# Head 0's row and exponentials before head 1's row in a graph-attention prologue

### What is the reference?

```python
def _L0_gnn_ref(x, adj, kernels, att_kernels):          # N=4096, DIN=128, F=64, H=2
    conv = jnp.einsum('nd,hdf->hnf', x, kernels)
    a_self = jnp.einsum('hnf,hf->hn', conv, att_kernels[:, :F])
    a_neigh = jnp.einsum('hnf,hf->hn', conv, att_kernels[:, F:])
    scores = jax.nn.elu(a_self[:, :, None] + a_neigh[:, None, :], alpha=1.0)
    mask = jnp.exp(adj * NEG_BIG) * NEG_BIG
    p = jax.nn.softmax(scores + mask[None, :, :], axis=-1)
    out = jnp.einsum('hnm,hmf->hnf', p, conv)
    return out.transpose(1, 0, 2).reshape(N, H * F)
...
x = _layernorm(x + _L0_gnn_ref(x, adj, L0_gnn_kernels, L0_gnn_att_kernels), axis=-1)
x = _layernorm(x + _L1_gnn_ref(x, adj), axis=-1)                            # adj.T @ x over degrees
x = _layernorm(x + _L2_gnn_ref(x, adj, L2_gnn_weight), axis=-1)             # adj @ x, two weights
x = _layernorm(x + _L3_gnn_ref(x, adj, L3_gnn_weight, L3_gnn_self_weight), axis=-1)
```

### Which lines change?

The one signal `guard_ready` is split. VectorE signals `row_ready` when `b_s` is made and again when `e_bias` is made, which it now makes ahead of the two reductions of the guard; ScalarE starts `sc` at the first of these. ScalarE makes head 0's row (its two PSUM banks are now filled first, as banks 0 and 1 and not 6 and 7), then head 0's exponentials of unit 0. Only then it waits for `guard_ready` and makes `eb` and head 1's row, and goes on with head 1's exponential of unit 0. `floor_r` waits for `sc` alone. GpSimd still waits for `eb`.

```diff
@@ -172,7 +172,9 @@
         m4_turned = sem("m4_turned")
         diag_ready = sem("diag_ready")
         top4_ready = sem("top4_ready")
+        row_ready = sem("row_ready")
         guard_ready = sem("guard_ready")
+        sc_ready = sem("sc_ready")
         eb_ready = sem("eb_ready")
         floor_ready = sem("floor_ready")
         ea_c_ready = sem("ea_c_ready")
@@ -443,7 +445,7 @@
 
             def self_terms(r):
 
-                nc.tensor.matmul(ps[:, (6, 7, 0, 1)[r], :], v_wide[:, r // ROUNDS, :],
+                nc.tensor.matmul(ps[:, (0, 1, 6, 7)[r], :], v_wide[:, r // ROUNDS, :],
                                  xT_all[:, r % ROUNDS * GW:(r % ROUNDS + 1) * GW],
                                  start=True, stop=True).then_inc(ea_summed, 1)
 
@@ -674,6 +676,8 @@
                                   for c0, c1 in (((0, GW), (GW, BW)) if h in cuts(n) else ((0, BW),))):
                     if n and c0 == 0:
                         act.wait_ge(raw_made, HEADS * (n - 1) + h + 1)
+                    if n == 0 and h == 1:
+                        second_row()
                     nc.scalar.activation(e_half(h)[:, c0:c1], ea_row[:, b % 2, h, c0:c1], ACT.Exp,
                                          bias=e_bias[:, h, u:u + 1], scale=sc[:, h, u:u + 1]).then_inc(e_made, 1)
 
@@ -712,17 +716,26 @@
                 normalise(att_chain[g], NORM, att_normed, g + 1, att_high, parts_a, g * LT, LT, piece,
                           g % 2 * LT)
 
-            act.wait_ge(guard_ready, 1)
-            nc.scalar.activation(sc[:], b_s, ACT.Exp)
-            nc.scalar.activation(eb[:], b_c, ACT.Exp, bias=guard[:, 4:5]).then_inc(eb_ready, 1)
-            for h in range(HEADS):
+            act.wait_ge(row_ready, 1)
+            nc.scalar.activation(sc[:], b_s, ACT.Exp).then_inc(sc_ready, 1)
+
+            def first_row(h):
+
                 act.wait_ge(ea_summed, ROUNDS * (h + 1))
-                bank = 6 * (1 - h)
-                last = nc.scalar.activation(ea_row[:, 0, h, :],
-                                            ps[:, bank:bank + 2, :].rearrange("p b n -> p (b n)"),
-                                            ACT.Exp, bias=guard[:, h:h + 1])
-            last.then_inc(ea_made, 1)
-            act.wait_ge(eb_ready, 1)
+                bank = 6 * h
+                nc.scalar.activation(ea_row[:, 0, h, :], ps[:, bank:bank + 2, :].rearrange("p b n -> p (b n)"),
+                                     ACT.Exp, bias=guard[:, h:h + 1]).then_inc(ea_made, 1)
+
+            def second_row():
+
+                act.wait_ge(guard_ready, 1)
+                nc.scalar.activation(eb[:], b_c, ACT.Exp, bias=guard[:, 4:5]).then_inc(eb_ready, 1)
+                first_row(1)
+                act.wait_ge(ea_made, 2)
+
+            first_row(0)
+            act.wait_ge(row_ready, 2)
+            act.wait_ge(sc_ready, 1)
             act.wait_ge(ea_made, 1)
 
             for n in range(UNITS):
@@ -882,12 +895,13 @@
                 nc.vector.tensor_scalar(b_c[:, h, :], ab[:, 2 * h + 1, :], top4[:, 2 * h:2 * h + 1], LOWEST,
                                         ALU.add, ALU.max)
             link(nc.vector.tensor_tensor(guard[:, 10:12], tops[:, :, 0], tops[:, :, 1], ALU.add))
-            nc.vector.tensor_scalar(b_s, b_c, 87.0, None, ALU.min)
+            nc.vector.tensor_scalar(b_s, b_c, 87.0, None, ALU.min).then_inc(row_ready, 1)
+            dve.wait_ge(row_ready, 1)
+            nc.vector.tensor_scalar(e_bias[:], b_s, -1.0, -1.0, ALU.mult, ALU.add).then_inc(row_ready, 1)
             link(nc.vector.reduce_max(guard[:, 9:10], guard[:, 10:12], AX.X))
-            nc.vector.tensor_scalar(e_bias[:], b_s, -1.0, -1.0, ALU.mult, ALU.add)
             link(nc.vector.tensor_scalar(guard[:, 6:7], guard[:, 9:10], -TOP, 0.0, ALU.add, ALU.max))
             nc.vector.tensor_scalar(guard[:, 4:5], guard[:, 6:7], -1.0, None, ALU.mult).then_inc(guard_ready, 1)
-            dve.wait_ge(eb_ready, 1)
+            dve.wait_ge(sc_ready, 1)
             nc.vector.reciprocal(floor_r[:], sc[:]).then_inc(floor_ready, 1)
 
             dve.wait_ge(floor_ready, 1)
```

### Where does the old version spend its time?

How to read it: one execution, slowest core, us unless ns; L and a number is a source line. 1 busy time by engine, 2 the same in 40 slices (tenths; PEclk the granted TensorE clock), 3 DMA queues, 4 the chain that set the end, 5 groups by cost and what they waited for, 6 DMA issues and landing times.

```text
span 868.2 us, 12205 instructions
## 1 busy us (share of the span) xinstructions
PE 786.5 (91%) x4542; PEld 341.4 (39%) x4542; DVE 526.6 (61%) x913; ACT 462.1 (53%) x661; POOL 458.3 (53%) x332
## 2 busy tenths in 40 slices
PE   6589898988899889898899999999999999999982
PEld 5111221211122112221115888875555554444442
DVE  4799999999999999999997243331121120000017
ACT  2778888769887698877981231212221322221244
POOL 1799999999999999998993110101001010000002
PEclk9899999999999999999999999999999999999996
DMA  9748989999789782620000465657575574674402
GB/s 161 87 66 137 102 99 112 117 154 144 77 168 95 112 108 49 166 52 1 1 1 13 120 172 135 158 135 155 104 172 114 115 172 100 117 174 98 97 0 97
DMA packets 249987, 92.40 MB, mean 106 GB/s; under 512 B 199312, under 2 KB 244048, under 8 KB 249936
## 3 DMA queue, kind: packets, MB, share of 16 engines
q1 hardware_dynamic: 236848, 74.75, 37.8%
q0 software_dynamic: 12672, 16.78, 21.1%
q10 hardware_dynamic: 416, 0.20, 0.1%
HBM read 89.59 MB, written 18.91 MB: 125 GB/s over the span
## 4 chain that ended last, share of the span: by engine, by line
PE 44%; DVE 33%; ACT 10%; issue 7%; POOL 2%; DMA 2%; POOLq 0%; DVEq 0%; SPq 0%; ACTq 0%
PE ps L580 25%; DVE xring L913 23%; PE ps L523 13%; DVE ps L906 8%; ACT ps L677 8%; DMA xn<-in_x 2%; POOL xring L389 1%; ACT xn L701 1%; PE ps L615 1%; PE ps L616 1%; PE ps L601 1%; PE ps L602 1%; PE ps L590 1%; DVE st L928 1%; POOL xring L421 1%
## 5 line engine op out<-in xcount | busy, mean ns | idle before, releaser
L389 POOL TENSOR_TENSOR xring<-xring,mring 128x512 f32<-128x512 f32 (+1 forms) x256 | 399.8, 1597 | 8.2 <-DVE xring L913 7.5
L677 ACT ACTIVATE ps<-ea_row,e_bias,sc 128x512 f32<-128x512 f32 (+1 forms) x398 | 339.4, 892 | 73.7 <-DVE xring L913 73.4
L913 DVE SCALAR_TENSOR_TENSOR xring<-ea_row,floor_r,ps 128x1024 f32<-128x1024 f32 x256 | 317.7, 1278 | 6.5 <-DVE ps L906 1.0
L483 PE MATMUL ps<-xring,convx 128*64 128x512 f32 x1024 | 256.1, 622 | 51.4 <-POOL xring L389 47.2
L483 PEld LDWEIGHTS ps<-xring,convx 128*64 128x64 f32 x1024 | 63.7, 138 | 233.5 <-POOL xring L389 133.6
L376 POOL TENSOR_TENSOR rstd<-var,minus_half 128x4 f32<-128x4 f32 (+1 forms) x20 | 22.7, 1135 | 229.1 <-DVE var L935 229.1
L491 PE MATMUL ps<-xring,eb 128*32 128x512 f32 x1024 | 137.9, 611 | 0.0
L523 PE MATMUL ps<-parts_a,stream 128*128 128x257 f16 x1024 | 114.2, 274 | 0.9 <-DVE parts_a L943 0.9
L580 PE MATMUL ps<-stream,ea_row 128*128 128x512 fp8e4 x512 | 113.0, 379 | 0.0
L580 PE MATMUL ps<-stream,parts_a 128*128 128x512 fp8e4 x512 | 113.0, 379 | 0.0
L523 PEld LDWEIGHTS ps<-parts_a,stream 128*128 128x128 fp8e4 x1024 | 99.8, 98 | 15.3 <-DVE parts_a L943 1.2
(11 more groups left out here) (111 smaller groups left out, 374.2 us busy)
## 6 DMA issues: line engine op xcount, KB each, us to landing
stream<-adj SPq DMA_DIRECT2D x7, 2048.0 KB, 10.3
adj<-in_adj POOLq DMA_DIRECT2D x10, 1024.0 KB, 17.5
adj<-in_adj POOLq DMA_DIRECT2D x10, 512.0 KB, 12.5
ea_row<-a_rows SPq DMA_DIRECT2D x6, 512.0 KB, 5.5
xn<-in_x SPq DMA_DIRECT2D x4, 512.0 KB, 9.1
out<-xn SPq DMA_DIRECT2D x8, 256.0 KB, 2.1
stream<-adj SPq DMA_DIRECT2D x1, 1536.0 KB, 7.6
adj<-in_adj POOLq DMA_DIRECT2D x4, 256.0 KB, 15.3
```

What stands on the lines that cost most here:

```text
L389: nc.gpsimd.tensor_tensor(rest, rest, mask_of(n, cols), ALU.mult).then_inc(p_made, 1)
L483: last = nc.tensor.matmul(ps[c * F:(c + 1) * F, 4 + h, :], convx[:, u, h, :], xring[:, n % XB, r * GW:(r + 1) * GW], start=u == 0, stop=u ...
L677: nc.scalar.activation(e_half(h)[:, c0:c1], ea_row[:, b % 2, h, c0:c1], ACT.Exp, bias=e_bias[:, h, u:u + 1], scale=sc[:, h, u:u + 1]).then ...
L913: nc.vector.scalar_tensor_tensor(out=xring[:, n % XB, h * BW:(h + 1) * BW], in0=ea_row[:, b % 2, h, :], scalar=floor_r[:, h, u:u + 1], in1 ...
```

### What were the times without the change?

| | before |
|---|---|
| median of 3 runs | 870.52 us (869.73 to 871.98) |
| the profiled execution's own time | 869.99 us |
| span of its profile | 868.2 us |
| busy PE / DVE / ACT / POOL | 786.5 / 526.6 / 462.1 / 458.3 us |
| L913, DVE, 256 times | 317.7 us, idle before them 6.5 us |
| L389, POOL, 256 times | 399.8 us, idle before them 8.2 us |
| L677, ACT, 398 times | 339.4 us, idle before them 73.7 us, mostly for L913 |

### Did it help?

The kernel needs nearly the same time, 0.19% more.

The changed kernel takes 873.26 us (871.08 to 874.27) against 871.48 us (869.14 to 872.57) for the kernel before, each the median of 20 runs: a ratio of 1.0019, with a 95% interval of 1.0012 to 1.0026. It is slower by 1.0 to 2.3 us, and lies outside the range that was forecast.

The account below looks back on a forecast made before the run. VectorE was taken to pace the attention units, with GpSimd nearly as busy, so how early VectorE passes its first unit counts. From 870.52 us, a 0.65 us gain gave 869.9 us, range 868.3 to 871.7 us.

Parts of the forecast that it names:

- the gain that did not come: VectorE's first unit: its first pair of operations ends 0.7 us earlier, 0.65 us of it carried to the end.
- the likeliest case of the forecast: Whole kernel: time within 0.3% of the kernel before, given a chance of 0.78.
- GpSimd's 2.2 us late start would be absorbed: GpSimd's scaling of convx slips from 26.68 to about 28.9 us; idle 1.48 and 1.04 us let it catch up.
- a ring of six buffers: Between GpSimd and VectorE's waits in the attention units: six buffers, expected to help cover GpSimd's 2.2 us slip.
- The way to the slower side that was named: GpSimd's casts 2.2 us late, VectorE waits for a mask, 1.5 us collision: about 873.6 us; slower by over 0.3%: 0.08.
- The times of the front: Before the units: head 0's row from 25.68 us, its half exponentials from 26.9, GpSimd's scaling slipping to about 28.9 us.
- The lead: VectorE's first unit: second half waits for ScalarE until about 31.15 us; gain 0.7 us, 0.65 us carried.
- VectorE's lead goes to the end of the units where nothing stops it: Attention units: VectorE paces them, so 0.65 us gained in its first unit is carried through to the end.

Follow-up runs that it names:

- the first variants: Changed kernel with eb early again; kernel before with eb alone late; both kernels with transpose and copy in units 7 and 8: 871.49, 873.65, 871.31, 871.35 us.

### Why was the prediction wrong, and where it was right?

The prediction was 869.9 us, 0.65 us less than before, with a range of 868.3 to 871.7 us. Measured were 873.26 us against 871.48 us, a ratio of 1.0019 (1.0012 to 1.0026), 1.8 us more. The forecast started from 870.52 us, the median of three runs, which 20 runs put at 871.48 us: of the 3.4 us between forecast and result, 1.0 us is this base, 0.65 us the gain that did not come, and 1.8 us the loss that was not foreseen. The change stayed within 0.3%, the likeliest case of the forecast, but on its slower side.

**The main cause** is one wait of VectorE for TensorE between units 3 and 4. VectorE copies the transposed row terms of all nodes there (`eaT`). TensorE makes the transpose for it behind units 0 and 1. These units wait for GpSimd's mask products, and the products come behind GpSimd's scaling of `convx` by `eb`, which the change made 2.07 us later. Ahead of the copy VectorE stood idle for 3.78 us; before, not at all. The wait swallowed VectorE's lead of 0.98 us and left the units ending 2.75 us later in the profile. With `eb` alone made late in the kernel before (`floor_r` and the first exponentials then wait for `sc` only), the copy waited 2.10 us and the kernel took 873.65 against 871.34 us. With `eb` made early again in the changed kernel 0.10 us of the wait was left, and the units, from the clipped terms on, took 433.45 us, against 433.68 us before and 436.45 us with the change.

**The step that failed** is that GpSimd's 2.2 us late start would be absorbed, as GpSimd catches up in its idle time and a ring of six buffers lies between it and VectorE. The ring is one path between them, and it did hold: with the copy moved five units later, GpSimd started just as late, VectorE waited nowhere for it, and the units took 0.99 us less than before. The step overlooked the second path, the copy in program order on VectorE and the transpose in program order on TensorE. It has no ring, and its slack before was none: the transpose ended at 43.21 us, and VectorE was ready for it at 43.22 us. The 1.48 us that GpSimd idles in 36 to 46 us could not help, since the transpose hangs on GpSimd's first two units: GpSimd's row of mask products ran from 32.10 to 42.96 us without a wait, and the idle time (0.42 and 1.07 us) came only behind that, when TensorE was already at the transpose. The Trainium skill states in "PSUM — Partial Sum Buffer", section "Engine vs sequencer instructions", that "ScalarE/VectorE/GpSimdE queues are strict FIFO" and that matmuls start and complete in program order. The trace agrees: behind the 282 ns copy VectorE's cut of unit 4 stood until 46.23 us, though ScalarE had made both halves of head 0's exponential for it by 41.84 us (40.35 + 1.49).

**The way to the slower side that was named** had the same root, GpSimd's late start, and the wrong link: casts 2.2 us late and a mask that comes late. The waits show no mask among those that hold VectorE back. Its price of 3.1 us was also above the measured 1.8 us.

**What was right.** The times of the front: head 0's row forecast from 25.68 us came at 25.63, its exponentials at 26.84 against 26.9 us, GpSimd's scaling at 28.75 against 28.9 us. The lead was mis-sized: 0.65 us were carried, and 0.98 us arrived at the copy, as VectorE's second combination in the first unit (L927) began at 30.87 and not 31.15 us: head 1's exponential ended at 30.84 us (29.63 + 1.21), not near 31.05 us. That VectorE's lead goes to the end of the units where nothing stops it was right as well: with the copy five units later, and so without the wait, the changed kernel took 869.63 us, and the kernel before with its copy at the same place 870.82 us. In that pair the lead is 1.19 us by the medians and 0.93 us by the units.

**Why the profile shows 3.9 us and the medians 1.8 us.** In the profiled pair the part behind the units is 1.15 us longer after. TensorE's last work is 64 equal matmuls. They took 9.04 us before and 10.17 us after, 1.13 us more, as TensorE was longer at the lower of its two clock levels, a granted clock of 0.50 (1.2 GHz) of full speed (2.4 GHz): over these matmuls the granted clock was 0.81 on average before and 0.71 after. The timeline and a window of the kernel before

```profile
843.12 9.04 PE L653 MATMUL ps<-xring,convx 128*128 128x128 f32 x64 [1.27 <-DVE xring L1068]
...
847.00:849.00 2.00, 2.00 (x17) 2.00 (x16) 1.76 (x8) 0.00 (x0) 0.00 (x0) 0.79 0.01 4
```

and of the kernel after

```profile
845.86 10.17 PE L655 MATMUL ps<-xring,convx 128*128 128x128 f32 x64 [1.27 <-DVE xring L1082]
...
847.00:849.00 2.00, 2.00 (x11) 2.00 (x11) 0.69 (x1) 1.60 (x3) 0.00 (x0) 0.50 0.00 0
849.00:851.00 2.00, 2.00 (x12) 2.00 (x11) 1.31 (x5) 0.00 (x0) 0.00 (x0) 0.50 0.00 0
```

differ so with no edit near. The profile of the kernel before and those of six variants of the two kernels have 9.04 us for the 64 matmuls and 409.2 to 409.9 us behind the units; the changed kernel's 10.17 and 410.4 us stand alone. Likewise 0.84 of the 2.77 us by which the transpose was late are eight matmuls at the lower clock, 1.90 us and not 1.06 us. With `eb` alone made late in the kernel before, TensorE had idled as long (10.17 against 10.16 us), and those eight took 1.06 us. Without these 0.84 us the transpose is 1.93 us late, close to the medians' 1.8 us. The timed runs say that the profiled pair was an uneven one. In the 35 runs that were timed beside the first variants the kernel before fell into two groups, 17 at 868.98 to 870.37 us and 18 at 871.34 to 872.43 us. With `eb` alone made late the two groups lay 2.0 us higher, at 871.55 to 871.96 us (4 runs) and 873.52 to 874.63 us (8 runs), and the changed kernel's runs at 871.08 to 872.35 us (8) and 873.18 to 874.27 us (12). The profile of the kernel before (869.99 us) is from the lower group and the changed kernel's (873.86 us) from the upper one; lower against lower and upper against upper the change costs 2.0 and 1.8 us (medians 871.7 against 869.7 us and 873.7 against 871.9 us). The 20 runs of the kernel before that were timed beside the changed kernel spread as wide, but without a clear gap. That the clock makes the groups is not shown: how it ran in each stretch of the timed runs is not on record. The Trainium skill says in "TensorE: Matmul & The Clock Gate", section "The HAM clock gate", that the number of matmuls that run slow varies from run to run of one kernel; by that, the profile's wait would be one draw of several. No run here shows it for one kernel twice; between variants that had idled alike ahead of them (10.16 to 10.17 us) the traces agree, as eight equal matmuls took 1.90, 1.94 or 1.06 us.

### What carries over to other kernels?

When a step slips, follow every path from it to the engine that sets the pace, small one-time copies and transposes included, and read the slack of each from the timeline; a ring of buffers covers only its own path. A wait without slack passes on a delay whole. A one-time consumer should stand some units behind its producer, with nothing that comes late between them: with the copy five units later the same change brought 0.9 to 1.2 us in place of costing 1.8, while moving producer and consumer together left a wait of 2.1 us.

### What did the runs show of the hardware?

In the profiles of eight kernels the eight matmuls that end unit 0 took 1.06 us in five and 1.90 to 1.94 us in three: the changed kernel, the changed kernel with transpose and copy in units 7 and 8, and the kernel before with its copy alone moved, where TensorE had idled only 8.32 us. The length of the idle time alone didn't decide it: the short and the long time both occur after 8.3 us and after 10.2 us. The granted clock in 36 to 46 us was 0.66 in the changed kernel and 0.75 with `eb` alone made late, where they took 1.06 us. In the changed kernel's profile they delayed the transpose behind them on TensorE by 0.84 us, and that reached VectorE. The last 64 matmuls of the program took 9.04 us in seven of the profiles and 10.17 us in the changed kernel's.
